# Second edge stage of a two-layer graph network: three group buffers, other load order, score weights earlier, weights multiplied in fours

## What was changed

In the second edge stage the buffers of gathered rows, one-hots and their transposes go from two groups to three, and the passes and gathers are written out in threes. The wide one-hots `ohf` shrink from two groups to eight steps. The weights are multiplied into four steps' rows at a time, and a group's first such multiply moves from the start of the next pass to the end of its own. Scores start the pass instead of coming at its sixth step; target scores are taken one pass earlier; transposes come in fours. In layer 0's tables the node features arrive in three pieces behind `w1`. In layer 0's nodes, `xTs` and the loads behind it wait until `w3`, `b2c` and `w2T` have arrived, 12 of 20 degree sums come after the bias product, and the score weights `vT` of layer 1 are made near the end of that stage. In the last layer norm VectorE normalises the last four tiles.

```diff
@@ layer 0 tables
-                    sp.dma_start(xT0[:, :, :], xT.rearrange("(c p) n -> p c n", p=P)).then_inc(in_x, 16)
-                    sp.dma_start(w1[:, :, :], W1[0:2 * D, :].rearrange("(c p) n -> p c n", p=P)).then_inc(in_x, 16)
-                    sp.dma_start(b1b[:, :], b1.partition_broadcast(P)).then_inc(in_x, 16)
+                    sp.dma_start(w1[:, :, :], W1[0:2 * D, :].rearrange("(c p) n -> p c n", p=P)).then_inc(in_w1, 16)
+                    for (first, end), arrived in zip(PIECES, in_xT):      # (0, 4), (4, 12), (12, NT)
+                        sp.dma_start(xT0[:, :, first * P:end * P],
+                                     xT[:, first * P:end * P].rearrange("(c p) n -> p c n", p=P)).then_inc(arrived, 16)
+                        if first == 0:
+                            sp.dma_start(b1b[:, :], b1.partition_broadcast(P)).then_inc(in_b1, 16)
...
@@ layer 0 nodes
+                    sp.dma_start(at[:, :, :], attn).then_inc(at_in, 16)
                     sp.dma_start(w3[:, :, :], W3.rearrange("(c p) n -> p c n", p=P)).then_inc(w23_in, 16)
                     sp.dma_start(b2c[:, :], b2).then_inc(w23_in, 16)
+                    sp.wait_ge(w23_in, 48)
                     sp.dma_start(m.xTs[:, :, :], xT.rearrange("(c p) n -> p c n", p=P)).then_inc(xT_in, 16)
...
                     def turn_x1(t):
+                        if t == NT - 2:
+                            pe.wait_ge(w_in, 32)
+                            pe.wait_ge(blk_made, 6)
+                            for r in range(R):
+                                for c in range(2):
+                                    last = mm(q_g[:, 0, 0:D], blks[:, c, r * P:(r + 1) * P], wn[:, r, c, :],
+                                              start=(r + c == 0), stop=(r == R - 1 and c == 1))
+                            last.then_inc(vT_made, 1)
...
-                    for t in range(NT):
+                    for t in range(8):
                         do(dve.scalar_tensor_tensor(g[:, 0, 0:STEPS], m.ntb[:, 0:STEPS], float(t * P), m.degs[:, 0:STEPS],
                                                     ALU.is_equal, ALU.mult, accum_out=m.deg[:, t:t + 1]))
...
@@ layer 1 table, TensorE
-                    pe.wait_ge(w_in, 48)
-                    pe.wait_ge(blk_made, 1)
-                    for r in range(R):
-                        for c in range(2):
-                            last = mm(pd[:, 0:D], blks[:, c, r * P:(r + 1) * P], wn[:, r, c, :],
-                                      start=(r + c == 0), stop=(r == R - 1 and c == 1))
-                    last.then_inc(vT_made, 1)
+                    pe.wait_ge(w_in, 32)
                     pe.wait_ge(vT_out, 1)
...
@@ layer 1 edges
-            G = sb(ctx, "G1", [P, 2, GU, ROW])
-            oh = sb(ctx, "oh1", [P, 2, GU, P], BF16)
-            ohf = sb(ctx, "ohf", [P, 2, GU, P])
-            ohT = sb(ctx, "ohT1", [P, 2, GU, P], BF16)
+            G = sb(ctx, "G1", [P, 3, GU, ROW])
+            oh = sb(ctx, "oh1", [P, 3, GU, P], BF16)
+            ohf = sb(ctx, "ohf", [P, 8, P])
+            ohT = sb(ctx, "ohT1", [P, 3, GU, P], BF16)
...
-            CH = 2
-            SCO = 5
+            CH = 4
...
@@ GpSimd: gather
-                                pool.wait_ge(s["summed"], (n - 2) * (GU // 2) + j // 2 + 1)
+                                pool.wait_ge(s["summed"], (n - 3) * (GU // 2) + j // 2 + 1)
...
@@ VectorE: body (old slots of the maxima were SCO + 2, 4, 5, 7, 8, 9)
-                            if prev and j == 0:
-                                largest_weight()
-                                messages(0)
+                            if now and j == 0:
+                                scores()
+                            if nxt and j in (10, 11, 13, 15):
+                                target_scores(n + 1, (0, 2, 1, 3)[(10, 11, 13, 15).index(j)])
                             if prev and j % CH == CH - 1 and j + 1 < GU:
-                                messages((j + 1) // CH)
+                                messages((j + 1) // CH, pb)
                             if prev and j and j % 2 == 0:
                                 accumulate(j - 2)
...
+                                if j == 12:
+                                    dve.wait_ge(s["edge_max"], n + 1)
+                                    dve.tensor_tensor(w8[:, 0, :], sc[:, 0, :], pm[:, 2, :], ALU.subtract).then_inc(s["less_max"], 1)
+                            if now and j == 15:
+                                largest_weight()
+                                messages(0, b)
...
@@ ScalarE: body
+                        if prev:
+                            widen(1, n - 1, pb)
                         if nxt:
-                            distances(0)
+                            distances(2, n + 1)
+                            turned(0, n + 1, nb)
                         if now:
                             copy(dT[:, :], pq[:, 1, :], s["scores_turned"], s["targets_copied"])
...
@@ TensorE: body
-                            if nxt and j >= 3:
-                                turn(j - 3)
                             if prev:
                                 messages(j)
-                            if now and j in (1, 2):
-                                for k in (0, 1):
-                                    target_scores(n, b, 2 + 2 * j + k)
+                            if nxt and j in (0, 1, 5, 7):
+                                for i in range(4):
+                                    turn((0, 1, 5, 7).index(j) * 4 + i)
+                            if nxt and j in (4, 5, 11, 12):
+                                for i in range(2):
+                                    target_scores(n + 1, nb, (4, 5, 11, 12).index(j) * 2 + i)
                             if now:
-                                if j == SCO + 1:
+                                if j == 0:
                                     turn_scores()
-                                if j == SCO + 3:
+                                if j == 2:
                                     turn_max()
-                                if j == SCO + 6:
+                                if j == 6:
                                     node_max()
-                                if j == SCO + 10:
+                                if j == 10:
                                     edge_max()
...
@@ last layer norm
+                    dve.wait_ge(f_rstd, 2 * (NT // FT))
+                    for t in range(NT - FT, NT):
+                        dve.tensor_scalar(y[:, t, :], y[:, t, :], std[:, 1, t:t + 1], std[:, 2, t:t + 1], ALU.mult, ALU.add
+                                          ).then_inc(f_last, 1)
```

More of the change, by code:

```diff
@@ L369, in gnn_kernel @@
             in_dst = sem(ctx, "in_dst")
-            in_x = sem(ctx, "in_x")
+            in_w1, in_b1 = sem(ctx, "in_w1"), sem(ctx, "in_b1")
+            PIECES = ((0, 4), (4, 12), (12, NT))
+            in_xT = [sem(ctx, f"in_xT{i}") for i in range(len(PIECES))]
             in_w1e = sem(ctx, "in_w1e")
@@ L503, in tables @@
                     def tables(t):
+                        for (first, _), arrived in zip(PIECES, in_xT):
+                            if t == first:
+                                pe.wait_ge(arrived, 16)
                         for k, (ps, done, free) in enumerate(((pa, A_mm, A_out), (pb, B_mm, B_out))):
@@ L799, in gnn_kernel @@
         at = sb(l1_weights, "at", [P, 2, 2])
+        blk = sb(l1_weights, "blk", [P, 2, 2 * H])
+        blks = sb(l1_weights, "blks", [P, 2, R * (P + 2 * H)])
+        vT = sb(l1_weights, "vT", [P, 2 * P])
+        blk0, blk_made, at_in, vT_made, vT_out = (l1_weights.enter_context(nc.semaphore(n)) for n in (
+            "blk0", "blk_made", "at_in", "vT_made", "vT_out"))
         w_in = l1_weights.enter_context(nc.semaphore("w_in"))
@@ L865, in _ @@
                         pool.sem_clear(handle)
+                    pool.memset(blks[:, :, :], 0.0).then_inc(blk0, 1)
+                    pool.memset(blk[:, :, :], 1.0).then_inc(blk0, 1)
+                    v = blk[:, :, :].rearrange("p c (s h) -> p c s h", s=2)
+                    pool.wait_ge(blk0, 2)
+                    pool.affine_select(out=v, in_=v, compare_op=ALU.is_ge, fill=0.0, base=0,
+                                       pattern=[[P, 2], [0, 2], [-HD, H]], channel_multiplier=1).then_inc(blk0, 1)
+                    pool.wait_ge(blk0, 3)
+                    pool.affine_select(out=v, in_=v, compare_op=ALU.is_gt, fill=0.0, base=HD,
+                                       pattern=[[-P, 2], [0, 2], [HD, H]], channel_multiplier=-1).then_inc(blk0, 1)
                 @block.tensor
@@ L956, in _ @@
                     dve.memset(eps[:, :], EPS_LN)
+                    bl = Chain(dve, blk_made)
+                    dve.wait_ge(at_in, 16)
+                    dve.wait_ge(blk0, 4)
+                    for c in range(2):
+                        for s in range(2):
```

(118 more changed lines are left out.)

98 lines of the change are left out of this document (33 added, 65 removed).

## The program it belongs to

```python
# layer 0: message passing
h = relu(concat([x[src], x[dst], ef]) @ W1 + b1)
agg = segment_sum(h @ W2 + b2, dst)
x = layernorm(x + (x + relu(concat([x, agg]) @ W3 + b3) @ W4 + b4))
# layer 1: attention over 8 relations and 8 heads of 32
h_all = einsum('nf,rof->rno', x, W)                 # a table of (type, node) rows
s = leaky_relu(h_src . attn_src + h_dst . attn_dst, 0.2)
w = exp(s - max(segment_max(s, dst), 0)[dst])
out = segment_sum(h_src * (w / (segment_sum(w, dst) + 1e-12)[dst]), dst)
x = layernorm(x + out)
```

## The kernel as it stood

| what | value |
|---|---|
| time of the profiled execution; its span | 1667.47 us; 1665.7 us |
| busy over the span: TensorE, VectorE, ScalarE, GpSimd | 1422.0, 1112.4, 872.6, 798.4 us |
| first 42 us: TensorE busy, VectorE busy | 20.97, 20.64 us |
| 720 to 765 us: TensorE busy | 38.49 us |
| 880 to 1000 us: TensorE busy | 105.72 us of 120 |
| 1200 to 1400 us: TensorE, VectorE, ScalarE, GpSimd busy | 164.91, 134.09, 111.25, 139.61 us |
| granted TensorE clock in that stretch | 0.80 |
| two neighbouring groups, node maxima of each begin (timeline) | 1301.11 us, 1325.53 us |
| scores of a group begin (timeline) | 1320.37 us |
| first messages of the group before begin (timeline) | 1311.84 us |

### Profiler output for the unedited kernel

The page is one execution under the profiler, slowest core; times in us unless marked ns, Lnnn a source line. Parts: engine busy times, 40 slices in busy tenths (PEclk is TensorE's granted clock), DMA queues, the critical chain, the costliest instruction groups (busy, mean ns, idle before and its releaser), DMA issues. The chain is left out here.

```text
span 1665.7 us, 33090 instructions
## 1 busy us (share of the span) xinstructions
PE 1422.0 (85%) x8320; PEld 1006.4 (60%) x8321; DVE 1112.4 (67%) x2026; ACT 872.6 (52%) x2149; POOL 798.4 (48%) x809
## 2 busy tenths in 40 slices
PE   4979999999999999869997899948888888888872
PEld 2447777676767777625664788836555555555551
DVE  4359999999999999843334322227666666666667
ACT  1357777777777777601122122265655565555522
POOL 0146666666666666500001000067767767766633
PEclk9989999999999999989999999958777777877776
DMA  3347676666666666671000234333333333333451
GB/s 138 103 136 198 191 199 186 195 190 196 186 199 187 202 186 198 148 269 46 0 1 0 78 131 156 131 113 100 99 89 96 88 87 92 95 90 89 88 48 62
DMA packets 156186, 211.78 MB, mean 127 GB/s; under 512 B 65444, under 2 KB 116840, under 8 KB 155368
## 3 DMA queue, kind: packets, MB, share of 16 engines
q0 software_dynamic: 45056, 139.90, 30.9%
q1 hardware_dynamic: 107672, 64.97, 13.3%
q10 hardware_dynamic: 3408, 6.29, 1.0%
HBM read 181.66 MB, written 29.43 MB: 127 GB/s over the span
## 5 line engine op out<-in xcount | busy, mean ns | idle before, releaser
L632 POOL DMA_INDIRECT G<-A_table,ixr x352 | 392.2, 1114 | 203.0 <-DVE hb L674 96.1
L1220 POOL DMA_INDIRECT G<-L_table,ixr x352 | 358.5, 1019 | 149.0 <-issue 85.5
L1485 PE MATMUL pw<-G,ohf 128*128 128x264 f32 x704 | 296.5, 531 | 66.0 <-DVE G L1261 64.3
L770 PE MATMUL pz<-w1e,ep 128*128 128x512 f32 x704 | 236.0, 417 | 8.5 <-DVE G L666 7.8
L666 DVE TENSOR_TENSOR G<-pz,G 128x1024 f32<-128x1024 f32 x176 | 215.0, 1222 | 30.6 <-PE pz L772 19.3
L772 PE MATMUL pz<-B,ohT 128*128 x704 | 220.6, 395 | 0.0
L1485 PEld LDWEIGHTS pw<-G,ohf 128*128 128x128 f32 x704 | 145.4, 250 | 110.5 <-DVE G L1261 49.6
L784 PE MATMUL pp<-hb,oh 128*128 128x512 f32 x616 | 174.0, 404 | 31.4 <-DVE hb L674 31.3
L674 DVE SCALAR_TENSOR_TENSOR hb<-G,hb 128x1024 fp32r<-128x1024 f32 x154 | 188.0, 1221 | 2.0
L729 ACT ACTIVATE hb<-G 128x1024 fp32r<-128x1024 f32 x154 | 161.1, 1046 | 3.3 <-DVE G L666 3.3
L784 PEld LDWEIGHTS pp<-hb,oh 128*128 128x128 f32 x616 | 110.3, 188 | 80.3 <-DVE hb L674 39.2
(11 more groups left out here) (210 smaller groups left out, 2041.4 us busy)
## 6 DMA issues: line engine op xcount, KB each, us to landing
ef<-in_efT SPq DMA_DIRECT2D x178, 128.0 KB, 3.5
L_table<-row SPq DMA_DIRECT2D x20, 1056.0 KB, 4.6
G<-A_table,ixr POOLq DMA_INDIRECT x352, 4.0
G<-L_table,ixr POOLq DMA_INDIRECT x352, 2.8
A_table<-Ab ACTq DMA_DIRECT2D x20, 256.0 KB, 2.0
meta_b<-in_meta SPq DMA_DIRECT2D x184, 4.0 KB
xT<-in_xT SPq DMA_DIRECT2D x1, 2560.0 KB
xTs<-in_xT SPq DMA_DIRECT2D x1, 2560.0 KB, 15.1
```

What stands on the lines that cost most here:

```text
L632: pool.indirect_dma_start(G[:, j % GR, :], None, A_dram, bass.IndirectOffsetOnAxis(ap=ixr[:, j:j + 1], axis=0)).then_inc(g_in[j % GR], 16)
L770: mm(z, ep[:, j // CE % 2, j % CE * P:(j % CE + 1) * P], m.w1e[:, w, :], start=(w == 0), stop=False)
L1220: pool.indirect_dma_start(G[:, b, j, :], None, T_dram, bass.IndirectOffsetOnAxis(ap=ixr[:, b, j:j + 1], axis=0)).then_inc(g_in[b][j], 16)
L1485: last = mm(pw[:, j // 2 % 2, 0:ROW], ohf[:, 1 - b, j, :], G[:, 1 - b, j, :], start=(j % 2 == 0), stop=(j % 2 == 1))
```

## On the chip

New time over old: 1.0213, so slower.

The changed kernel takes 1702.22 us (median of 4 runs, 1701.51 to 1702.7) against 1666.83 us before: ratio 1.0213, 95% interval 1.0195 to 1.023. It is 35.4 us slower, and 70 us above the end of the range forecast. The profiled span goes from 1665.7 to 1699.8 us, by 34.1 us.

A forecast was written before the change was run, and what follows sets the result against it. It took three nearly level streams (GpSimd, TensorE, VectorE) in the second edge stage as the bound, with GpSimd's wait removable. Savings of 46 + 8 + 4 + 10 + 2 = 70 us from 1666.83 us gave 1597 us, range 1563 to 1632.

The forecast's parts named there:

- third buffers set the gathers free: Second edge stage: with three group buffers GpSimd's 59.9 us wait for TensorE can go, its stream falling to 447.6 us.
- a group would take 22.2 us: Second edge stage: 22.2 us a group, 2.2 us less, 46 us over 21 groups; the ceiling was 20.3 us a group.
- The 24.4 us from which the forecast started: Second edge stage: the steady rhythm per group before the change, from which the 2.2 us saving was taken.
- TensorE's busy time: Second edge stage: about 20 us of work a group, less some 2 us for transposes issued in fours.
- The rival named for the slower side: Second edge stage: in-order waits stretch the 15.9 us scores-to-first-message chain; 27 us a group, about 1698 us; slower chance 0.05.
- TensorE's clock: Second edge stage: granted clock of about 0.8, with TensorE 82% busy.
- The multiply of four steps' rows: Second edge stage, VectorE: four multiplies at 1.22 us replace eight of 0.689 us, saving 0.6 us a group.
- The other stages, put at 24 us: Outside the second edge stage: savings of 8 + 4 + 10 + 2 us.
- the first gather of the first edge stage: Kernel start: TensorE's 16.6 us wait for the first load shrinks, limited by VectorE's counts; 8 us gained.
- The bias columns, put at 4 us: Layer 0's nodes: the 10.9 us wait for the bias columns gives 4 us.
- the first gather of the second edge stage: Ahead of it, the 9.4 us wait before the score weights goes nearly whole; 10 us with the copy behind it.
- The last stretch: Kernel end: the last layer norm, normalised on VectorE, gives 2 us.

## Review

### Why the prediction was wrong

The main cause of the loss is the new order of the pass in the second edge stage. It puts the whole chain of a group inside one pass: its scores, the maxima per step and per node, the exponents of the weights, the capped weights and the first multiply. With the old stage put back alone, all else changed, the one run took 1644.2 us instead of 1702.2 us: the new stage costs 58.0 us, and everything else in the change gains 22.6 us. With the chain's links moved nearer to their producers, and the same work and buffers, the new stage took 28.1 us less. The third buffer and the narrower one-hots were not run by themselves; ScalarE's wait for TensorE to free the narrower one-hots is 1.1 us over 1200 to 1600 us.

- **That third buffers set the gathers free, and that this is worth time.** This step failed. GpSimd's wait for TensorE to have read a buffer was 59.9 us and is 59.7 us, with a group at 26.05 us instead of 23.70. Where the wait fell with three buffers, the group was still no shorter than before the change: over 400 us of the stage it was 56.2 us in the kernel before, and 21.5 us with three buffers and the chain's links moved forward, at 24.48 us a group. With the old order, two buffers and TensorE's stalls filled by matmuls without use, a group took 22.48 us and the wait was 20.9 us. So in the new order this wait did not set the time of a group. Only in the last of these kernels do VectorE's scores wait for gathers in most groups (15 times, 22.6 us with the first groups); whether a third buffer would help there was not tried.
- **That a group would take 22.2 us.** It takes 26.05 us, from 23.70. The 24.4 us from which the forecast started was one pair of groups; from the mean of 23.70 us the forecast is 1.5 us a group, 31 us and not 46. The prediction let the chain from scores to weights count for nothing in its likeliest case. In the new order it goes from 14.7 to 24.45 us, in a pass of 27.1 us, because its links stand behind other work in the order of an engine: the copy of the targets behind a copy of transposed one-hots, the node maxima behind target scores and messages (5.0 us after their input was ready), the cap of the weights behind the next group's target scores. In the two passes of the old order that were read, each of these began at most 1.1 us behind its input's end. The Trainium skill, "PSUM — Partial Sum Buffer", section "Engine vs sequencer instructions", says that matmuls start and complete in program order and that the other engines' queues are strict first in, first out; the trace agrees, with those 5.0 us of ready maxima behind earlier matmuls. Moving only these links nearer to their producers, with the same work, took 28.1 us off, to 1674.2 us. The chain there is still 20.4 us, and new waits appeared at the seam of two passes; what of the remaining 30 us belongs to which slot was not tried. TensorE's busy time, forecast to fall by some 2 us a group, rose from 19.5 to 21.1 us.
- **The rival named for the slower side came true.** It was this mechanism, a chain strung with in-order waits, at 27 us a group and 1698 us; measured are 26.05 us and 1702.2 us. That the total comes so near is partly luck: it started from 24.4 us a group, and it put 24 us to the other stages, where 18.1 us were gained ahead of the first scores of the second edge stage. Its chance of 0.05 was far too small, as the lengths of the chain and of the pass were in hand, and the new order has the scores, the weights and the first multiply all inside one pass.
- **TensorE's clock, which the prediction took as fixed at about 0.8.** It fell from 0.79 to 0.73 over 1200 to 1600 us, and of 2.35 us lost per group 1.6 us is longer busy time of TensorE. Matmuls without use in the stalls of the new order raised the clock to 0.91 and brought the kernel to 1674.1 us, 28.1 us less. But the old order gains 21.7 us by the same means, to 1622.5 us. So the lower clock is a cost in both orders. They are 58.0 us apart with the stalls as they are and 51.6 us with the stalls filled: by this comparison 6 us of the 58 us are the clock's, and as the old order reached 0.98, it may be more. With the chain's links moved forward the filled kernel took 1658.1 us, so the 28 us of that move shrink to 16 us where the stalls are filled in both; a part of what a stall costs came by way of the clock.
- **The multiply of four steps' rows.** Right in sign: 0.6 us a group was forecast. With two steps' rows in the new order the kernel took 18.2 us more, 0.88 us a group.
- **The other stages, put at 24 us.** Near in sum, 22.6 us by the run with the old stage back, but partly by luck: in that run's trace 17.7 us lie ahead of the first scores, where 22 us were forecast, 0.9 us behind the last ones, and 4.7 us inside the second edge stage, whose code is the old one, for a reason left open. The parts are wrong too. In the changed kernel the first gather of the first edge stage comes 5.9 us earlier, where 8 us were forecast, and that stage then gains 1.9 us more. The bias columns, put at 4 us, bring nothing: their wait is 12.4 us after 10.9 us, and their copy starts 4.8 us earlier where the last gather of the stage ahead starts 7.8 us earlier. From there to the first gather of the second edge stage 13.3 us are gained, where 10 us were forecast. The last stretch, from the first instruction of the final layer norm, went from 31.3 to 31.0 us, not by 2 us.

### What to carry to other kernels

In a software pipeline over several engines, write down the chain of one group with the time of each link, and for every link what stands ahead of it in its engine's order; a new order that puts the whole chain inside one pass can make the chain the pass, as here with 24.45 of 27.1 us. Before pricing a removed wait, ask who paces the engine that waits: here a third buffer gave nothing, as the pass set the rhythm of the gathers. When several stalls of a us or two fall in every pass, look at the granted clock in the windows; in this kernel they were paid again as slower work, at a clock of 0.73.

### What the runs showed of the hardware

Windows of 1 us in the changed kernel, where TensorE stood from 1322.6 to 1324.7 us and again for 0.85 us at 1325.6 us (first number after the width: TensorE busy; the clock is the third from the end):

```profile
1323.00:1324.00 1.00, 0.00 (x0) 0.00 (x0) 0.96 (x2) 1.00 (x3) 0.83 (x1) 1.00 0.49 135
1324.00:1325.00 1.00, 0.31 (x1) 0.30 (x2) 0.89 (x2) 1.00 (x5) 0.87 (x1) 1.00 0.46 110
1325.00:1326.00 1.00, 0.62 (x6) 0.31 (x4) 0.30 (x1) 0.28 (x1) 0.69 (x2) 1.00 0.07 25
1326.00:1327.00 1.00, 0.53 (x3) 0.53 (x4) 0.81 (x3) 0.00 (x0) 0.70 (x2) 0.74 0.51 135
1327.00:1328.00 1.00, 1.00 (x5) 0.61 (x5) 0.00 (x0) 0.00 (x0) 1.00 (x2) 0.50 0.51 135
...
1333.00:1334.00 1.00, 0.44 (x4) 0.34 (x4) 0.14 (x1) 0.34 (x1) 0.69 (x2) 0.65 0.00 0
1334.00:1335.00 1.00, 1.00 (x9) 0.80 (x8) 0.00 (x0) 0.00 (x0) 0.62 (x1) 0.50 0.51 135
```

The level falls after the stalls, when TensorE is at work again; in the same view it is 0.50 from 1334 to 1343 us, with TensorE busy throughout, and one step's messages take 1.23 us there instead of 0.69 us. The Trainium skill, "TensorE: Matmul & The Clock Gate", section "Part 1: The HAM clock gate (the "warmup" mystery)", says that the clock is gated by how busy the engine has been recently; the trace agrees, with the fall behind the idle stretch.

The surprise is how cheap the remedy is. Eighteen transposes without use, put into three stalls of every pass, take 1.08 + 0.82 + 0.60 = 2.5 us of a pass in their timeline, yet a group gets 1.3 us shorter, 24.76 us instead of 26.05; with the old second edge stage 24 of them bring the group from 23.47 to 22.48 us.
